# An audio tower on one core: expert loads and answer stores issued by SyncE instead of ScalarE, and five new order tables

## The chip, the cores and the metric

The kernel runs on one NeuronCore of a Trainium2 chip. The core has five engines with an instruction queue each: TensorE (PE), VectorE (DVE), ScalarE (ACT), GpSimd (POOL) and SyncE (SP), which only issues DMAs here. They run independently and meet at semaphores. An instruction that waits for a semaphore holds up all that stands behind it on its own engine. The metric is the device time of one launch in microseconds (us), lower is better. The kernel before took 8656.89 us, the median of three runs (8655.72 to 8659.45).

## The reference, cut to what matters

The input is 32 signals of 80,000 samples. Each becomes 626 tokens of 128 numbers (a DCT of frames of 128 samples), and each token array passes four stages:

```
h = dct(frames(x))                                  # 626 tokens x 128
h = h + bidirectional_mamba(layernorm(h))           # stage 1
h = h + moe_ffn(layernorm(h))                       # stage 2: 8 experts, each token takes 2
h = h + window_attention(layernorm(h))              # stage 3
h = h + pattern_ffn(layernorm(h))                   # stage 4: top 64 of 512, top 128 of 256, top 64 of 512
```

Stage 2 in the reference computes all eight experts and keeps two per token:

```
raw = softmax(flat_x @ gate_w + gate_b)
top_w, top_idx = top_k(raw, 2)
hh = gelu(einsum('td,edh->teh', flat_x, w1) + b1)
expert_out = einsum('teh,ehd->ted', hh, w2) + b2
combined = einsum('ted,te->td', expert_out, gate_output)
```

## The kernel before, in words

**Pipeline over signals.** A hardware loop runs over b. In each pass, stage 1 works on signal b, stage 2 on b-1, stage 3 on b-2 and stage 4 on b-3 (`STAGE_LAG`). With 32 signals there are 29 passes in the loop, three shortened ones unrolled before it and three after.

**What sets the order.** Each engine has one Python generator per stage, cut into pieces by `yield`. A string of digits per engine (`PE_ORDER`, `ACT_ORDER`, `DVE_ORDER`, `POOL_ORDER`, `SP_ORDER`) says from which stage the next piece is taken. So the order on an engine is fixed when the program is built, and at run time it goes strictly in that order.

**Stage 1.** PE projects the tokens in 20 half units into `pS` (L553): in each of two directions two of 48 columns, four `xs` units, all six of four taps, and four `zs` units of one tap. ACT applies Silu to each (L835 to L843), and PE may be at most two half units ahead of ACT. With half unit 8 PE also transposes the decays, and ACT copies them to `dAT` (L833). SP stores them to DRAM (L307) and reads them back as twelve broadcast tiles `ab` in a ring of four (L316). For each of twelve chunks DVE scans such a tile (L1051), and multiplies it into the PE product of the chunk (L1059, L1062, which wait for `mix_ps`).

**Stage 2.** DVE ranks the tokens by expert and fills `tile_e`, the expert of each of 17 tiles of 128 rows (L1125), and `slot`, each row's place. POOL scatters the rows to DRAM by ten indirect DMAs (L432). ACT reads `tile_e` into registers (`expert_of_tiles`, L341) and issues the load of the weights of the first three tiles (578 KB each, L875, ring of three), later one more load per tile, and a store of the answers for each two tiles (L881). SP loads the routed rows (L329): the first two groups at once, behind the scatter. PE turns the rows (L650), multiplies by W1 (L662), ACT applies Gelu (L895), PE multiplies by W2 (L673). POOL gathers the answers (L440).

**Stage 4.** DVE finds the largest 64 or 128 values by rounds of MAX8 (L1201) and MATCH_REPLACE8 (L1203), eight values per round. The first group of tiles (three tiles of 512 columns) and then the second (two tiles of 512) go through eight rounds each.

`u2T`, the transposed input of the gate, shares its memory with `hid`.

Of the kernel before, what the change touches and what calls it, by code (L numbers as in the profile page):

```python
# [13 lines left out]
P = 128  # L14
# [4 lines left out]
W = TILES * P  # L19
# [15 lines left out]
E = 8  # L35
KB = 4
MT = 2 * TILES + E - 1
GROUPS = (MT + 3) // 4
# [31 lines left out]
for _name, _n in SETUP:  # L70
# [24 lines left out]
PE_ORDER = ("14444143432231313111213111111113111111111111111142122211114111111111111111111111111111111111111142441111"  # L95
            "111241112111111122441143224212221221222442424244442424224244242244224222444444343433")
ACT_ORDER = ("44441133234132111131141131211111111111111111121112411111111111112121141114441212412143122424122141244342"
             "2124224422442244442444232242424424242242222444433")
DVE_ORDER = ("34241442421411124444444444411111111111111114111141141414444444444444444444443444444441444444144444444344"
             "4444444444434343342")  # L100
POOL_ORDER = ("321121143113133333323314")


SP_ORDER = ("1121113111111322244")
# [30 lines left out]
def audio_tower(nc, NB, consts_d, setup_d, x_d, out_d, rows_d, experts_d, routed_d, answers_d):  # L135
    ctx = ExitStack()
    with ctx:
        def sb(name, shape, dt=F32):
            return ctx.enter_context(nc.sbuf_tensor(name, shape, dt))
# [69 lines left out]
        un = sb("un", [P, TILES, P])  # L209
        chosen = sb("chosen", [P, TILES + 1, E])  # L210
# [11 lines left out]
        u2T = hid[:].rearrange("p k j t -> p (k j t)")[:, 0:W]  # L222
# [64 lines left out]
        def tiles_of(p):  # L287

            return min(2, MT - 2 * p)
# [29 lines left out]
        def sp_stage2(sp, b):  # L319

            for g in range(GROUPS):
                n = min(4, MT - 4 * g)
                if g < 2:
                    sp.wait_ge(scattered.s, scattered(b, 160))
                    sp.wait_ge(G["moe_done"].s, G["moe_done"](b, 0))
                else:
                    yield
                    sp.wait_ge(G["tile_done"].s, G["tile_done"](b, 4 * (g - 2) + 2))
                sp.dma_start(rows[:, g % 2 * 4:g % 2 * 4 + n, :],  # L329
                             routed_d[4 * g * P:(4 * g + n) * P, :].rearrange("(t p) d -> p t d", p=P)).then_inc(G[f"rows{g % 2}"].s, 16)  # L330

# [7 lines left out]
        def expert_of_tiles():  # L339

            loads, found = nc.values_load_multi_w_load_instructions(tile_e[0:1, 0:MT], engines=[mybir.EngineType.Activation], min_val=0, max_val=E - 1)  # L341
            return found
# [514 lines left out]
        def act_stage2(act, b):  # L857
# [9 lines left out]
            yield  # L867

            act.wait_ge(weights_in, 64)
            act.wait_ge(G["tiles_done"].s, G["tiles_done"](b, 1))  # L870
            which = expert_of_tiles()
            act.wait_ge(G["tile_done"].s, G["tile_done"](b, 0))

            def weights(i):
                act.dma_start(expert[i % WR][:], experts_d[bass.ds(which[i], 1), :, :].rearrange("o p c -> p (o c)")).then_inc(G[f"expert{i % WR}"].s, 16)  # L875

            def answers(p):

                n = tiles_of(p)
                act.wait_ge(G["kept"].s, G["kept"](b, 2 * p + n))  # L880
                act.dma_start(answers_d[2 * p * P:(2 * p + n) * P, :].rearrange("(t p) d -> p t d", p=P),  # L881
                              turned[:, 2 * p % 4:2 * p % 4 + n, 0, :]).then_inc(G[f"y_out{p % 2}"].s, 16)

            for i in range(WR):
                weights(i)

# [11 lines left out]
            def keep(i):  # L898
# [3 lines left out]
                if i + WR < MT:  # L902
                    weights(i + WR)
                if i % 2 == 0 and i:
                    answers(i // 2 - 1)
# [13 lines left out]
            answers(PAIRS - 1)  # L919
# [472 lines left out]
```

## Time and profile before

| | |
|---|---|
| median of three runs | 8656.89 us |
| the profiled execution | 8659.45 us |
| its span, first to last instruction | 8657.7 us |
| mean granted TensorE clock | 0.737 |
| busy: DVE / PE / ACT / POOL | 87% / 74% / 34% / 34% |
| one pass in the middle of the loop (L1168 to L1168) | 259.4 us |

A busy share is taken over the whole span. A pass is read best from one repeating instruction to the next. DVE holds the largest share. In the rows below, the number in brackets at the end of a timeline row is the idle time of the engine ahead of the instruction, with what ended it; "issue" there means that nothing the profile shows was waited for. ACTq and SPq are the queues of ACT and SP: DMA issues and register instructions, which don't count as busy.

### The profile page before, as it was taken

What the parts mean: (1) busy time and instruction counts of PE and PEld (TensorE: products, weight loads), DVE (VectorE), ACT (ScalarE), POOL (GpSimd) and SP (SyncE); (2) the same over time, 40 slices, a digit from 0 to 9 for tenths busy, and PEclk for the clock granted to TensorE, in tenths of its full rate; (3) what the DMA queues carried; (4) which work ended last, traced back from release to release, by engine and by line L of the source; (5) the groups of instructions that cost most, each with busy time, mean ns of one, the idle gap of its engine ahead of it and who ended that gap; (6) DMA issues with size and microseconds to landing.
All of it is one profiled execution on the core that took longest, in us unless ns stands there. A gap on an engine that the chain in (4) does not pass through costs nothing.

```text
span 8657.7 us, 109166 instructions
## 1 busy us (share of the span) xinstructions
PE 6390.9 (74%) x31240; PEld 4747.2 (55%) x31240; DVE 7529.8 (87%) x22604; ACT 2947.9 (34%) x6444; POOL 2974.0 (34%) x3187
## 2 busy tenths in 40 slices
PE   6777778777778777777777778777778777778633
PEld 4655556555556555565555555555555555555422
DVE  3269998889998889998888999888999888999998
ACT  2233333333333333333333333333333333333311
POOL 2244333244333244333244333243333233333330
PEclk8777777776777777777786777776777786777655
DMA  2322222212222221222221222221222221222200
GB/s 69 91 75 63 62 77 73 68 61 61 62 77 73 68 61 61 62 77 75 66 62 60 62 77 76 65 63 58 62 78 74 65 63 59 62 79 73 65 6 3
DMA packets 342763, 561.43 MB, mean 65 GB/s; under 512 B 33728, under 2 KB 261792, under 8 KB 341664
## 3 DMA queue, kind: packets, MB, share of 16 engines
q10 hardware_dynamic: 152576, 357.68, 13.2%
q1 hardware_dynamic: 168992, 153.36, 6.2%
q0 software_dynamic: 20480, 41.98, 1.6%
q8 instruction: 311, 5.10, 0.2%
q14 instruction: 404, 3.31, 0.1%
HBM read 484.15 MB, written 68.74 MB: 64 GB/s over the span
## 4 chain that ended last, share of the span: by engine, by line
DVE 65%; PE 18%; issue 8%; ACTq 3%; ACT 3%; POOL 2%; DMA 1%; DVEq 0%; SPq 0%; POOLq 0%
DVE m L1201 20%; DVE work L1203 20%; PE pS L553 8%; DVE a L1203 3%; DVE ab L1051 3%; PE pM L662 2%; DVE lg L1153 2%; ACTq L341 2%; PE pM L673 2%; DVE stats L1010 2%; DVE Mt L1062 2%; DVE red L1168 1%; DMA ab<-decay_rows 1%; PE pD L783 1%; DVE Xw L1059 1%
## 5 line engine op out<-in xcount | busy, mean ns | idle before, releaser
L1203 DVE MATCH_REPLACE8 work<-m,work 128x256 f32<-128x256 f32 (+1 forms) x4192 | 2157.1, 523 | 0.0
L1201 DVE MAX8 m<-work 128x8 f32<-128x256 f32 (+1 forms) x4192 | 2014.6, 527 | 0.0
L662 PE MATMUL pM<-turned,expert 128*128 128x128 f32 x4352 | 853.5, 360 | 288.1 <-ACT turned L908 279.5
L662 PEld LDWEIGHTS pM<-turned,expert 128*128 128x128 f32 x4352 | 764.6, 264 | 424.7 <-issue 402.9
L895 ACT ACTIVATE hid<-pM,expert 128x128 f32<-128x128 f32 x2176 | 623.1, 371 | 1082.2 <-PE pM L662 1077.6
L553 PE MATMUL pS<-u_fm,wconv_s 128*128 128x315 f32 (+1 forms) x3072 | 919.6, 454 | 39.5 <-ACT Cs L837 39.5
L401 POOL TENSOR_TENSOR yg<-xs,zs 128x525 f32<-128x525 f32 (+1 forms) x256 | 195.4, 795 | 2102.0 <-ACT xs L850 2102.0
L673 PE MATMUL pM<-expert,hid 128*128 128x128 f32 x4352 | 843.1, 353 | 0.0
L450 POOL TENSOR_TENSOR lg<-lg,red 128x640 f32<-128x640 f32 x256 | 384.5, 1538 | 1275.9 <-DVE red L1159 1275.9
L673 PEld LDWEIGHTS pM<-expert,hid 128*128 128x128 f32 x4352 | 713.5, 248 | 88.9 <-issue 50.0
L553 PEld LDWEIGHTS pS<-u_fm,wconv_s 128*128 128x128 f32 (+1 forms) x3072 | 519.6, 175 | 422.2 <-issue 115.7
L778 PE MATMUL pD<-cst,a 128*128 128x128 f32 x640 | 158.1, 396 | 587.8 <-DVE a L1212 463.8
L1201 DVE MAX8 m<-a 128x8 f32<-128x512 f32 x768 | 504.8, 678 | 17.6 <-issue 16.5
L1051 DVE TENSOR_TENSOR_SCAN ab<-ab,cst 121x488 f32<-121x488 f32 x384 | 445.9, 1168 | 75.8 <-DMA ab<-decay_rows 74.9
L479 POOL TENSOR_TENSOR lg<-lg 128x640 f32<-128x640 f32 x224 | 340.4, 1545 | 405.8 <-DVE lg L1164 400.6
L778 PEld LDWEIGHTS pD<-cst,a 128*128 128x128 f32 x640 | 110.7, 203 | 649.1 <-issue 616.9
L1059 DVE TENSOR_TENSOR Xw<-pS,dts 121x256 f32<-121x256 f32 x384 | 155.9, 406 | 345.5 <-PE pS L571 345.2
L373 POOL TENSOR_TENSOR rstd<-vare,mhalf 128x5 f32<-128x5 f32 x160 | 188.3, 1177 | 707.9 <-DVE vare L1016 707.9
L553 PE MATMUL pS<-u_fm,cst 128*128 128x315 f32 x512 | 221.1, 580 | 236.4 <-ACT xs L840 234.0
L908 ACT COPY turned<-pM 128x256 f32<-128x256 f32 (+1 forms) x544 | 196.1, 360 | 582.7 <-issue 300.8
L432 POOL DMA_INDIRECT routed_rows<-un,slot x320 | 332.6, 1039 | 105.8 <-issue 105.8
L783 PE MATMUL pD<-cst,selT 128*128 128x128 f32 x1280 | 288.8, 397 | 97.6 <-ACT selT L978 96.2
(223 smaller groups left out, 13301.1 us busy)
## 6 DMA issues: line engine op xcount, KB each, us to landing
expert<-in_experts ACTq DMA_DIRECT2D x544, 578.0 KB
ab<-decay_rows SPq DMA_DIRECT2D x384, 230.7 KB
rows<-routed_rows SPq DMA_DIRECT2D x128, 256.0 KB, 3.1
answer_rows<-turned ACTq DMA_DIRECT2D x256, 128.0 KB, 3.9
x_sb<-in_x SPq DMA_DIRECT2D x32, 256.0 KB
out<-hk SPq DMA_DIRECT2D x32, 256.0 KB
routed_rows<-un,slot POOLq DMA_INDIRECT x320
rows<-answer_rows,slot POOLq DMA_INDIRECT x320
```

The lines of the kernel that those rows point to most:

```text
L432: nc.gpsimd.indirect_dma_start(routed_d, bass.IndirectOffsetOnAxis(ap=slot[:, k:k + 1], axis=0), un[:, k % TILES, :], None, bounds_check=M ...
L450: last = nc.gpsimd.tensor_tensor(lg[:, w, :], lg[:, w, :], red[:, 0, :], ALU.subtract)
L479: last = nc.gpsimd.tensor_tensor(lg[:, w, :], lg[:, w, :], lg[:, w + n, :], ALU.add)
L553: last = nc.tensor.matmul(pS[0:rows, 512 * (n % 3):512 * (n % 3) + HQ], wt, tap(d, i, half * HQ, HQ), start=(j == 0), stop=(j == len(block ...
L662: last = nc.tensor.matmul(pM[:, bank(i) + j * P:bank(i) + (j + 1) * P], w1_of(i, j), turned[:, (i + 2) % 4, 1, :], start=True, stop=True)
L673: last = nc.tensor.matmul(at, hid[:, i % 2, j, :], w2_of(i, j), start=False, stop=(j == KB - 1))
L778: last = nc.tensor.transpose(pD[:, j * P:(j + 1) * P], a1[:, t, j * P:(j + 1) * P], ident)
L783: last = nc.tensor.matmul(pD[:, 512:512 + P], selT[:, j * P:(j + 1) * P], c("op")[:, j * P:(j + 1) * P], start=(j == 0), stop=(j == 3))
L895: last = nc.scalar.activation(hid[:, i % 2, j, :], pM[:, at:at + P], ACT.Gelu, bias=b1_of(i, j))
L1051: nc.vector.tensor_tensor_scan(decays, decays, c("scan_src", WIN), 0.0, ALU.mult, ALU.add).then_inc(G["scanned"].s, 1)
L1201: link(nc.vector.max(m[i], now[i]), len(tiles) - 1)
L1203: link(nc.vector.match_replace(work[i], m[i], now[i], GONE), len(tiles) - 1 if r or firsts is None else 0)
```

## The change

SP now reads `tile_e` into its registers, and issues the expert loads and the answer stores as well as the routed rows. ACT issues no DMA any more. `u2T` gets memory of its own. All five order strings are new.

```diff
-SP_ORDER = ("1121113111111322244")
+SP_ORDER = ("1122111311111132222222222222222222222222244")
...
+        u2T = sb("u2T", [P, W])
...
-        u2T = hid[:].rearrange("p k j t -> p (k j t)")[:, 0:W]
...
+            sp.wait_ge(weights_in, 64)
+            sp.wait_ge(G["tiles_done"].s, G["tiles_done"](b, 1))
+            which = expert_of_tiles(sp)
+
+            def weights(i):
+                sp.wait_ge(G["tile_done"].s, G["tile_done"](b, max(i + 1 - WR, 0)))
+                sp.dma_start(expert[i % WR][:], experts_d[bass.ds(which[i], 1), :, :].rearrange("o p c -> p (o c)")).then_inc(G[f"expert{i % WR}"].s, 16)
...
+            for i in range(WR):
+                weights(i)
+            yield
+
+            sp.wait_ge(scattered.s, scattered(b, 160))
+            sp.wait_ge(G["moe_done"].s, G["moe_done"](b, 0))
+            routed(0)
+            routed(1)
+            for i in range(MT):
+                if i + WR < MT:
+                    yield
+                    weights(i + WR)
+                if i % 4 == 1 and i // 4 + 2 < GROUPS:
+                    yield
+                    routed(i // 4 + 2)
+                if i % 2 == 1 or i == MT - 1:
+                    yield
+                    answers(i // 2)
...
-            loads, found = nc.values_load_multi_w_load_instructions(tile_e[0:1, 0:MT], engines=[mybir.EngineType.Activation], min_val=0, max_val=E - 1)
+            loads, found = nc.values_load_multi_w_load_instructions(tile_e[0:1, 0:MT], engines=[mybir.EngineType.SP], min_val=0, max_val=E - 1)
...
-            act.wait_ge(weights_in, 64)
-            act.wait_ge(G["tiles_done"].s, G["tiles_done"](b, 1))
-            which = expert_of_tiles()
-            act.wait_ge(G["tile_done"].s, G["tile_done"](b, 0))
...
-            for i in range(WR):
-                weights(i)
...
-                if i + WR < MT:
-                    weights(i + WR)
-                if i % 2 == 0 and i:
-                    answers(i // 2 - 1)
```

**SP, from the store of the decays to the first broadcast tiles.** Before (`expert` are the weight buffers, `rows` the routed rows, `ab` the broadcast decays):

```order
L307 DMA decay_rows<-dAT 48x122 [waits scanned]
L324 ISA
L329 DMA rows<-routed_rows 128x4x128 [waits moe_done,scattered] x2
L309 ISA
L316 DMA ab<-decay_rows 121x488 [waits m_done,dA_out]
L316 DMA ab<-decay_rows 121x488 [waits m_done] x3
```

The same place now:

```order
L307 DMA decay_rows<-dAT 48x122 [waits scanned]
L372 TENSOR_LOAD tile_e [waits tiles_done,weights_in]
L372 ISA x34
L326 ISA
L327 ISA [waits tile_done]
L327 DMA expert<-in_experts 128x1156
L327 ISA [waits tile_done]
L327 DMA expert<-in_experts 128x1156
L327 ISA [waits tile_done]
L327 DMA expert<-in_experts 128x1156
L348 ISA
L334 DMA rows<-routed_rows 128x4x128 [waits moe_done,scattered]
```

The register reads and three weight loads stand between the store of the decays and the two row loads; the `ab` loads follow these as before.

**DVE, from the gate's logits to the time step.** `lgt` and `sm` belong to the gate, `dtw` to the time step, `work` and `a` are the round of the first group. Before:

```order
L1097 TENSOR_TENSOR lgt<-lgt,sm 128x40
L1201 MAX m<-work 128x8 x2
L1201 MAX m<-a 128x8
L1203 MATCH_REPLACE work<-m,work 128x512 x2
L1203 MATCH_REPLACE a<-m,a 128x512
L1100 TENSOR_REDUCE sm<-lgt 128x5
```

Now:

```order
L1103 TENSOR_TENSOR lgt<-lgt,sm 128x40
L1106 TENSOR_REDUCE sm<-lgt 128x5
L1107 RECIPROCAL sm<-sm 128x5
L1108 TENSOR_TENSOR lgt<-lgt,sm 128x40
L1110 MAX top<-lgt 128x8 x5
```

The round between the two halves of the gate has gone behind the time step's first instructions.

**DVE, the first scans.** `ab` are the decays, `Xw` the first product of a chunk. Before:

```order
L1203 MATCH_REPLACE work<-m,work 128x512 x2
L1049 ISA
L1051 SCALAR_TENSOR_TENSOR ab<-ab,cst 121x488 x2
L1058 ISA
L1059 TENSOR_TENSOR Xw<-pS,dts 121x256
```

Now, from the end of the first group's selection:

```order
L1218 SCALAR_TENSOR_TENSOR a<-a 128x512
L1055 ISA
L1057 SCALAR_TENSOR_TENSOR ab<-ab,cst 121x488
L1234 REGISTER_ALU
L1200 MEMSET tick 128x1
L1207 MAX m<-a 128x8 x2
L1209 MATCH_REPLACE work<-m,a 128x512 x2
L1057 SCALAR_TENSOR_TENSOR ab<-ab,cst 121x488
```

Before, both scans stood behind seven rounds of the second group. Now the first stands ahead of all its rounds, the second behind one, and three more rounds follow before `Xw`.

## Rows read from the trace of the kernel before

**Rows 1.** Busy time in five passes of 259.4 us, summed.

```profile
sum 1297.10, PE 987.16 PEld 735.80 DVE 1174.13 ACT 462.04 POOL 463.29; mean PE 197.43 PEld 147.16 DVE 234.83 ACT 92.41 POOL 92.66
```

**Rows 2.** Waits of DVE in these passes: total us, times, longest.

```profile
DVE Xw L1059 <- PE pS L571: 54.4, 5, 11.0
DVE h L1137 <- POOL hk L487: 24.3, 5, 4.9
```

**Rows 3.** A wait of ACT over the whole span: total us, times, longest.

```profile
ACT xs L840 <- issue: 350.5, 31, 11.5
```

**Rows 4.** Timeline of ACT around the reads: start, us, instruction, idle ahead.

```profile
3945.43 0.52 ACT L840 ACTIVATE xs<-pS,cst 128x315 f32<-128x315 f32 x1
3955.69 1.38 ACTq L875 DMA_DIRECT2D expert<-in_experts  x3
3957.48 1.35 ACT L840 ACTIVATE xs<-pS,cst 128x315 f32<-128x315 f32 x3 [11.53 <-issue]
3961.83 0.24 ACT L833 COPY dAT<-pS 48x105 f32<-48x105 f32 x1 [0.83 <-PE pS L553]
```

**Rows 5.** Register reads in this pass: ns min/median/max, first and last start.

```profile
L341 ACTq FUSED_REGOPS  x17: 3/147/700, 3945.3 to 3954.8; - x17
L341 ACTq TENSOR_LOAD <-tile_e x1: 1277/1277/1277, 3944.0 to 3944.0; - x1
```

**Rows 6.** The same instructions in the last pass but two.

```profile
L341 ACTq FUSED_REGOPS  x17: 147/147/158, 8083.3 to 8086.9; - x17
L341 ACTq TENSOR_LOAD <-tile_e x1: 1257/1257/1257, 8082.0 to 8082.0; - x1
```

**Rows 7.** Timeline of DVE in the same pass.

```profile
3924.90 0.20 DVE L1097 TENSOR_TENSOR lgt<-lgt,sm 128x40 f32<-128x40 f32 x1
3928.78 0.18 DVE L1100 TENSOR_REDUCE sm<-lgt 128x5 f32<-128x40 f32 x1
3937.45 0.21 DVE L1042 SCALAR_TENSOR_TENSOR dtA<-dts,cst 121x48 f32<-121x48 f32 x1
3953.81 0.06 DVE L1194 MEMSET tick<- 128x1 f32 x1 [0.15 <-DVE a L1212]
3971.36 2.23 DVE L1051 TENSOR_TENSOR_SCAN ab<-ab,cst 121x488 f32<-121x488 f32 x2
3984.64 0.42 DVE L1059 TENSOR_TENSOR Xw<-pS,dts 121x256 f32<-121x256 f32 x1 [11.04 <-PE pS L571]
```

**Rows 8.** Timeline of ACT at the head of the pass.

```profile
3923.03 0.70 ACT L810 COPY u_fm<-pS 128x640 f32<-128x640 f32 x1
3924.08 1.28 ACT L863 ACT_TABLE_LOAD   x1
3939.66 0.52 ACT L835 ACTIVATE Bw<-pS,cst 16x315 f32<-16x315 f32 x1
```

**Rows 9.** Timeline of PE; it records each product of the program twice.

```profile
3939.05 4.41 PE L553 MATMUL pS<-u_fm,wconv_s 128*128 128x315 f32 x16
3973.07 2.05 PE L662 MATMUL pM<-turned,expert 128*128 128x128 f32 x16 [0.25 <-ACT turned L913]
3980.94 2.29 PE L553 MATMUL pS<-u_fm,cst 128*128 128x315 f32 x8
```

**Rows 10.** Timeline of SP's queue.

```profile
3962.19 0.33 SPq L307 DMA_DIRECT2D decay_rows<-dAT  x1
3962.72 0.94 SPq L329 DMA_DIRECT2D rows<-routed_rows  x2
3963.84 22.09 SPq L316 DMA_DIRECT2D ab<-decay_rows  x5
```

**Rows 11.** Stretches: us, busy of PE, PEld, DVE, ACT, POOL; clock, DMA share, GB/s.

```profile
3955.50:3962.50 7.00, 4.44 (x9) 2.62 (x9) 7.00 (x17) 2.79 (x7) 0.00 (x0) 0.50 0.68 255
3962.50:3966.50 4.00, 4.00 (x13) 1.67 (x13) 4.00 (x12) 1.28 (x3) 0.00 (x0) 0.83 0.73 164
3953.50:3958.00 4.50, 0.00 (x0) 0.00 (x0) 4.35 (x12) 0.52 (x2) 1.00 (x1) 0.51 0.34 105
```

More of the change, by code:

```diff
@@ L91 @@
 )
[L95 to L99, printed above, removed]
+PE_ORDER = ("14444413333232413111121111111111111111111111114211211121111111111111141111111121111111111111211111411111"
+            "111111111141412241221122324243224422222222224424442444442222442422424244444444343433")
+ACT_ORDER = ("44441133433231241111111111111111111111111111111121111141111111212111131114412214141221142222342234422224"
+             "222244422243442444444444222424422242244422444433")
+DVE_ORDER = ("43241442214111244441441444111111111114111111111114444444441441444434444444444444444444444434444444444444"
              "4444444444434343342")
-POOL_ORDER = ("321121143113133333323314")
-SP_ORDER = ("1121113111111322244")
+POOL_ORDER = ("432121111113333333323314")
+SP_ORDER = ("1122111311111132222222222222222222222222244")
 def merged(order, *stages):
@@ L319, in sp_stage2, with routed @@
         def sp_stage2(sp, b):
-            for g in range(GROUPS):
-                n = min(4, MT - 4 * g)
[L323 to L327, printed above, removed]
+            sp.wait_ge(weights_in, 64)
[4 more added lines that the diff above has]
+                sp.dma_start(expert[i % WR][:], experts_d[bass.ds(which[i], 1), :, :].rearrange("o p c -> p (o c)")).then_inc(G[f"expert{i % WR}"].s, 16)
+            def routed(g):
+                n = min(4, MT - 4 * g)
+                if g >= 2:
                     sp.wait_ge(G["tile_done"].s, G["tile_done"](b, 4 * (g - 2) + 2))
@@ L330, in sp_stage2, with answers @@
                              routed_d[4 * g * P:(4 * g + n) * P, :].rearrange("(t p) d -> p t d", p=P)).then_inc(G[f"rows{g % 2}"].s, 16)
+            def answers(p):
+                n = tiles_of(p)
+                sp.wait_ge(G["kept"].s, G["kept"](b, 2 * p + n))
+                sp.dma_start(answers_d[2 * p * P:(2 * p + n) * P, :].rearrange("(t p) d -> p t d", p=P),
+                             turned[:, 2 * p % 4:2 * p % 4 + n, 0, :]).then_inc(G[f"y_out{p % 2}"].s, 16)
+            for i in range(WR):
[15 more added lines that the diff above has]
+                    answers(i // 2)
         def sp_stage4(sp, b):
@@ L337, in sp_stage4, with expert_of_tiles @@
             yield
-        def expert_of_tiles():
-            loads, found = nc.values_load_multi_w_load_instructions(tile_e[0:1, 0:MT], engines=[mybir.EngineType.Activation], min_val=0, max_val=E - 1)
+        def expert_of_tiles(sp):
+            loads, found = nc.values_load_multi_w_load_instructions(tile_e[0:1, 0:MT], engines=[mybir.EngineType.SP], min_val=0, max_val=E - 1)
             return found
@@ L865, in act_stage2 @@
             nc.scalar.activation(lgt[:, 1], lgt[:, 1], ACT.Exp).then_inc(G["gate_exp"].s, 1)
-            yield
-            act.wait_ge(weights_in, 64)
-            act.wait_ge(G["tiles_done"].s, G["tiles_done"](b, 1))
-            which = expert_of_tiles()
-            act.wait_ge(G["tile_done"].s, G["tile_done"](b, 0))
[L874 to L882, printed above, removed]
-            for i in range(WR):
-                weights(i)
             def gelu(i):
@@ L918, in act_stage2 @@
             yield from keep(MT - 1)
-            answers(PAIRS - 1)
         def act_stage3(act, b):
```

## The prediction

> **What bounds the kernel now.** I read the page's busy shares first, then one pass of the loop, then what DVE waits for in it, and followed the longest wait back. DVE is busy 1174.13 us in five passes of 259.4 us together [rows 1], 234.8 us per pass, and 24.6 us idle. So a pass costs DVE's work plus DVE's waits, and an edit counts only by what it does to these waits, as long as DVE's work stays as it is (it does: the same instructions, moved). The largest wait is 54.4 us in five passes [rows 2], about 11 us each, for PE's product of the first chunk (`Xw`, L1059). The reader should see it in the pass from 3886 us on: DVE ends its scans, and starts `Xw` at 3984.64 after 11.04 us idle [rows 7]. The next is 24.3 us in five passes for POOL's copy at the end of a pass [rows 2], which the order strings leave where it was.
>
> Why PE is late shows on ACT. Between two Silus, at 3945.43 and 3957.48, ACT is idle 11.53 us with "issue" as the cause, and the first expert load leaves at 3955.69 [rows 4]. In the gap stand the register reads: the load of `tile_e` at 3944.0, 17 register operations up to 3954.8 [rows 5]. ACT's queue is in order, so the Silus stand behind them, PE may not run more than two half units ahead, and it sits too. This happens in 31 passes, 350.5 us in all [rows 3].
>
> **The change part by part.** Work by the dates of that pass.
>
> *Taken from ACT.* The 11.53 us gap goes, with 17 loads and 9 stores per pass. Of the latter I count nothing: ACT is busy 92.4 of 259.4 us [rows 1], and DVE shows no wait for it later in the pass.
>
> *DVE's head.* The second half of the gate now follows the first at once. Before, a round of three tiles (3924.90 plus 0.20, to 3928.78, 3.7 us) [rows 7] hid the exponential between them. Now DVE waits for it. ACT must first copy `u_fm`, which ended at 3923.7 [rows 8] and comes about 1.5 us later, since PE does one more pattern product and the gate ahead of its input. Then come the table load of 1.28 us [rows 8] and the exponential, 0.3: DVE goes on at 3926.9 instead of 3925.0, a new wait of 1.9 us. Bounds: 0.5, if the copies are not later, and 3.0, if they are late by twice that. The round moves behind the time step's start, so `dtA` (3937.45 [rows 7]) comes 3.7 less 1.9 earlier, at 3935.6.
>
> *The projections.* The first Silu followed `dtA` by 2.2 us, with 0.5 for another activation in between (3939.66 [rows 8]); now it starts at 3937.4, and the pattern Gelu with two table loads that stood after it is gone. Half unit 1 is through ACT at 3938.4 to 3939.4. PE starts half unit 3 at 3938.5. A half unit of four taps costs 4.41/2 = 2.2 us, one of one tap 2.29/4 = 0.57 [rows 9]. Three and three of them and the transpose end at 3947.1, and `dAT` is there at 3947.4 instead of 3962.07 [rows 4]. So far the change gives 14.6 us.
>
> *SP.* These 14.6 us are not DVE's to keep. SP stores the decays at 3947.5, and only then reads `tile_e`: its values come with the rank step right behind `dtA`, ten us earlier, but the read stands behind the store. What the reads cost on SP no row shows. On ACT they took 3944.0 to 3955.69, 11.7 us to the first load [rows 4, 5]; in a late pass 8082.0 to about 8087.2, 5.2 us [rows 6]: 1.26 for the load and 17 pairs at 0.22. In the slow case the operations reach 700 ns, in the fast one 158. I take 5.3: SP has nothing else to do, and its issues in [rows 10] follow one another without such gaps. The other end, 11.7, I keep for the range. So the first expert load leaves at 3953.3. The three loads (1.73 MB) left at 3955.69 and were in by 3962.5, while 255 GB/s moved over 7 us [rows 11]: 6.4 us. They are in at 3959.7. The row loads are issued 1.8 us after the first expert load and the `ab` loads behind them, on the same queue. With 0.5 MB of rows 1.7 us more, and `ab0` 1.5 more (the 164 GB/s stretch of [rows 11] moves 656 KB in 4 us, rows and first `ab`), the rows are in at 3961.4 and `ab0` at 3962.9. Before, `ab0` was issued at 3963.84 [rows 10], and nobody waited: DVE came to it at 3971.36 [rows 7].
>
> The Trainium skill's page "DMA: Bandwidth & Descriptors", section "Issuing engines are not separate DMA queues", says that DMAs of all issuing engines interleave on the same 16 DMA engines, so that another issuer saves issue time alone. By that rule the move to SP would cost the transfers nothing. Its section "Two DMAs through the same engine are not ordered" says that descriptors within one queue start in order, and by this the rows and `ab0` stand behind 1.73 MB that were on another queue before. My sum goes by the second; the first is the rival "no queueing" below.
>
> *DVE meets `ab0`.* The first scan now stands right behind the selection of the first group, and DVE is there at 3953.81 [rows 7] plus 1.9 = 3955.7. It waits 7.2 us. Then a scan (1.1), four rounds of two tiles (2.5 each; seven of them fill 3953.81 to 3971.36 [rows 7]) and a scan: ready for `Xw` at 3975.1. Before, seven rounds stood ahead of it; three of them, 7.5 us, are now done later and change nothing in the sum.
>
> *PE meets the rows.* PE turns the first rows before three four-tap half units are done. It gets there at 3955.2 and idles 6 us to 3961.4. Then 6.6 us for the three, 1.0 for the first tile's products (2.05 for two [rows 9]), 2.3 for four one-tap units, and 1.4 from the last of them to `Xw` (3983.2 to 3984.64 [rows 7, 9]). After an idle stretch the granted clock stood at 0.5 until PE had worked again for some 5 us [rows 11]; at half speed for 5.5 us it loses 2.7. Sum 3975.4. Bounds: nothing lost, or twice that.
>
> *The sum.* Waits of DVE up to `Xw`: 1.9 + 7.2 + 0.3 = 9.4 us against 11.04. Gain 1.64 us per pass, times 31: 51 us. The rest of the pass I cost at nothing: the same DVE work, the ring of four `ab` as before, and the rounds of the 256 wide tiles between the chunks and whatever stage 2's tiles may delay on ACT and PE. The profiled execution took 8659.45 us, 1.75 over its span, and the median 2.6 less. 8659.45 - 51 = 8608, on the median's footing **8606 us**.
>
> **The rivals.**
>
> *Slow reads on SP.* The reads stall on SP as on ACT, 11.7 us instead of 5.3. Then the expert loads, the rows and `ab0` all come 6.4 us later; DVE waits 13.6 us at the first scan, right behind the selection where it has no cover, and PE is late by as much. 9.4 + 6.4 = 15.8 us of waits, 4.8 more than before, times 31 is 148: 8657 + 148 = 8805. It is slower than before from 6.9 us of reads on. For it: 31 of 32 passes on ACT were slow. Against: the one fast pass, and SP's idle queue.
>
> *No queueing.* The rows and `ab0` come through beside the experts. Both would be in some 4.5 us earlier, bounded by the row issue at 3955.1, and DVE's waits would be near 5.2: 5.8 less, times 31: 8477. For it: before, the rows needed nothing of the expert queue, and the mean rate of 255 GB/s [rows 11] may leave room. Against: it is one queue now, with three loads put in first.
>
> *A wash.* The head costs 3 us instead of 1.9 and the clock takes its full toll, or the order strings bring a small wait among the chunks, which follow one another more closely now. Then the handoff moves and nothing else: 8657.
>
> The change not doing what it says is no rival: ACT's reads are gone from its queue.
>
> **How the numbers follow.** Forecast 0.42 (own range 8530 to 8685), slow reads 0.28, wash 0.17, no queueing 0.13. The range must reach far into the rivals of both signs: 8515 to 8815. What a measurement here can tell is about 0.2%, 17 us, or 0.55 us per pass. Faster: most of the forecast and no queueing, 0.49. Same: part of the wash and of the forecast, 0.18. Slower: slow reads and the rest, 0.33.
>
> **What would show it.** ACT's 11.53 us "issue" gap must be gone. `dAT` should be copied some 22 us after the gate's first half (L1097 before) instead of 36.9 [rows 4, 7]. SP's time from TENSOR_LOAD to its first expert load is 5.3 (forecast) or 11.7 (slow reads). DVE's longest wait should be the first scan's, for the DMA of `ab`, 7 us; if it is for `Xw` on PE, the rows or the clock were mis-sized; if there is none, there was no queueing. The gate's wait should be 1.9. A pass should take 257.8 us, and I am wrong in kind if waits arise behind the chunks, or if the end of the pass grows.

## The result, and the profile after

The changed kernel took 8796.02 us in the median of four runs (8783.76 to 8805.42), against 8656.31 us: ratio 1.0163, interval 1.0145 to 1.018. It is slower by 140 us, 4.5 us in each of 31 passes. Its profiled execution took 8713.84 us, some 80 us less than its other runs. So that trace can explain 54 us (8713.84 against 8659.45), and what the other executions add had to be found in a second profile.

The busy times of the changed kernel, over the span and then summed over five passes from one L1174 to the sixth (3647.7 to 4953.6 us), to be held against [rows 1]:

```profile
PE 6334.4 (73%) x31240; PEld 4645.0 (53%) x31240; DVE 7611.2 (87%) x22604; ACT 2746.7 (32%) x6293; POOL 2970.7 (34%) x3187
...
sum 1305.90, PE 980.83 PEld 719.98 DVE 1187.59 ACT 428.80 POOL 462.46; mean PE 196.17 PEld 144.00 DVE 237.52 ACT 85.76 POOL 92.49
```

A pass takes 261.2 us instead of 259.4. DVE's waits fell from 24.6 to 23.7 us, the way that was forecast (by 1.64 us). But DVE is busy 237.5 us instead of 234.8, with the same instructions: 2.7 us per pass, 83 us over 31 passes. The waits of DVE in these passes (total us, times, longest), to be held against [rows 2]:

```profile
DVE ab L1057 <- DMA ab<-decay_rows: 44.9, 9, 9.1
...
DVE sm L1106 <- ACT lgt L896: 6.7, 5, 3.5
...
DVE Xw L1065 <- PE pS L602: 1.2, 3, 0.7
```

The wait for PE's product of the first chunk is gone, and a wait for `ab`, nearly as long, stands in its place. The dates of one pass, DVE, ACT, SP's queue and PE mixed, against [rows 4, 7, 10]:

```profile
3945.61 0.20 DVE L1103 TENSOR_TENSOR lgt<-lgt,sm 128x40 f32<-128x40 f32 x1
...
3966.06 0.24 ACT L864 COPY dAT<-pS 48x105 f32<-48x105 f32 x1 [0.21 <-PE pS L584]
...
3966.42 0.33 SPq L307 DMA_DIRECT2D decay_rows<-dAT  x1
...
3972.91 1.41 SPq L327 DMA_DIRECT2D expert<-in_experts  x3
...
3974.50 1.09 SPq L334 DMA_DIRECT2D rows<-routed_rows  x2
...
3975.78 1.75 SPq L316 DMA_DIRECT2D ab<-decay_rows  x3
...
3981.06 0.48 PE L681 MATMUL pM<-cst,rows 128*128 128x128 f32 x1 [6.88 <-DMA rows<-routed_rows]
...
3983.10 1.18 DVE L1057 TENSOR_TENSOR_SCAN ab<-ab,cst 121x488 f32<-121x488 f32 x1 [8.35 <-DMA ab<-decay_rows]
...
3995.30 0.42 DVE L1065 TENSOR_TENSOR Xw<-pS,dts 121x256 f32<-121x256 f32 x1
```

`dAT` is copied 20.5 us after the gate's first half (L1103), as against 36.9 before. The store leaves at once, then comes a hole of 6.5 us for the register reads, then the experts, the rows and `ab` in one queue. DVE stands at its first scan for 8.35 us.

**Where the 2.7 us of work come from.** One group holds them. Durations are ns, minimum/median/maximum; the changed kernel first, then the kernel before:

```profile
L1247 DVE SCALAR_TENSOR_TENSOR a<-work,a x160: 404/623/1645, 687.6 to 8646.2; 128x256 f32<-128x256 f32 x160
```

```profile
L1241 DVE SCALAR_TENSOR_TENSOR a<-work,a x160: 404/413/1560, 674.4 to 8591.8; 128x256 f32<-128x256 f32 x160
```

It ends the selection over the tiles of 256 columns in stage 4, with three and two instructions per pass, each of 0.41 us in nearly all of the kernel before. In the changed kernel three of the five take longer. What POOL and DVE do there:

```profile
4069.36 1.54 POOL L481 TENSOR_TENSOR lg<-lg,red 128x640 f32<-128x640 f32 x1 [14.11 <-DVE red L1165]
...
4079.82 1.53 POOL L481 TENSOR_TENSOR lg<-lg,red 128x640 f32<-128x640 f32 x1
...
4080.00 1.63 DVE L1247 SCALAR_TENSOR_TENSOR a<-work,a 128x256 f32<-128x256 f32 x1
...
4081.79 0.42 DVE L1247 SCALAR_TENSOR_TENSOR a<-work,a 128x256 f32<-128x256 f32 x1
...
4082.34 0.41 DVE L1247 SCALAR_TENSOR_TENSOR a<-work,a 128x256 f32<-128x256 f32 x1
...
4108.06 3.21 POOL L510 TENSOR_TENSOR lg<-lg 128x640 f32<-128x640 f32 x2 [5.55 <-DVE lg L1170]
...
4109.26 0.62 DVE L1247 SCALAR_TENSOR_TENSOR a<-work,a 128x256 f32<-128x256 f32 x1
...
4110.00 1.55 DVE L1247 SCALAR_TENSOR_TENSOR a<-work,a 128x256 f32<-128x256 f32 x1
```

At 4080.00 POOL has just begun the last of eight sums on `lg` (4079.82, 1.53 us). DVE's instruction ends 0.28 us behind it, and its two neighbours, with POOL idle, take 0.42 and 0.41. The same happens at 4109.26 and 4110.00 under L510, and 0.28 us is the distance in all 93 slow ones of the run, three in each of 31 passes. The excess is 1.22 + 0.21 + 1.14 = 2.57 us per pass. L1247 reads two operands from SBUF, and so does the sum on POOL. Between them DVE ran MAX8 and MATCH_REPLACE8 beside POOL all the time, and those kept their 0.41 us. The Trainium skill's page "SBUF — State Buffer", section "SBUF: two separate sides", says that a VectorE operation with two SBUF inputs and a GpSimd operation that reads SBUF hold one port pair in turn, each for its whole instruction. The trace agrees: DVE's instruction ends 0.28 us behind POOL's each time, and the two with POOL idle take 0.42 and 0.41 us. The run without the overlap follows below.

The kernel before had shown it once. The maximum of 1560 ns above is in a shortened pass at the end, where the same two instructions meet POOL's sums:

```profile
8394.95 3.22 POOL L456 TENSOR_TENSOR red<-lg 128x640 f32<-128x640 f32 x2 [4.58 <-ACT lg L938]
...
8395.50 1.27 DVE L1241 SCALAR_TENSOR_TENSOR a<-work,a 128x256 f32<-128x256 f32 x1
...
8396.89 1.56 DVE L1241 SCALAR_TENSOR_TENSOR a<-work,a 128x256 f32<-128x256 f32 x1
```

**Where the other runs lose 80 us more.** The second profile of the same kernel took 8808.04 us, 12 us over the median of the other four. Its five passes from 3691.9 to 5011.7 us take 264.0 us each, with DVE busy as long as in the first:

```profile
sum 1319.80, PE 971.71 PEld 711.50 DVE 1187.60 ACT 429.30 POOL 463.14; mean PE 971.71 PEld 711.50 DVE 1187.60 ACT 429.30 POOL 463.14
...
DVE ab L1057 <- DMA ab<-decay_rows: 62.6, 8, 12.6
```

```profile
4017.82 0.33 SPq L307 DMA_DIRECT2D decay_rows<-dAT  x1
...
4026.20 1.41 SPq L327 DMA_DIRECT2D expert<-in_experts  x3
...
4036.83 1.17 DVE L1057 TENSOR_TENSOR_SCAN ab<-ab,cst 121x488 f32<-121x488 f32 x1 [12.63 <-DMA ab<-decay_rows]
```

From the store to the first expert load it is 8.4 us here instead of 6.5. Over 22 passes in the middle, from the start of TENSOR_LOAD to the start of the first expert load, the trace gives 6.1 us in every pass of the first profile, and 8.1 us on average in the second (6.1 to 9.4). The register operations show why. The rows below are from the source view, the first profile and then the second:

```profile
L372 SPq FUSED_REGOPS  x544: 147/147/181, 173.7 to 8135.2; - x182
```

```profile
L372 SPq FUSED_REGOPS  x544: 3/147/1398, 178.6 to 8229.3; - x182
```

The median is 147 ns in both. The maximum is 181 ns in one and 1398 ns in the other: the reads stall on SP too, in nearly every pass, mostly for some 0.7 us at a time. The DVE wait at the scan grows from 8.7 to 12.3 us on average, by 3.6 us. The reads account for 2.0 of them. Another 1.1 come from ACT: `dAT` is copied 12.4 us behind `dtA` on average, against 11.3 in the first profile. ACT stands idle for 2.16 us ahead of the copy in the pass shown, where it was 0.21 before.

### The profile page after: what moved, and what is told of

The parts are those of the page before. It is cut to its first block, busy times and chain, and to the rows that moved or that the text cites. A ratio compares the mean times of both kernels' runs of the same rounds, so it can differ in the third digit from the quotient of the medians.

```text
span 8712.0 us, 109604 instructions
## 1 busy us (share of the span) xinstructions
PE 6334.4 (73%) x31240; PEld 4645.0 (53%) x31240; DVE 7611.2 (87%) x22604; ACT 2746.7 (32%) x6293; POOL 2970.7 (34%) x3187
## 4 chain that ended last, share of the span: by engine, by line
DVE 62%; PE 18%; issue 7%; DMA 4%; ACT 3%; SPq 2%; POOL 2%; DVEq 0%; ACTq 0%; POOLq 0%
DVE work L1209 20%; DVE m L1207 20%; PE pS L584 6%; DVE a L1209 3%; DVE lg L1159 2%; DMA ab<-decay_rows 2%; DMA rows<-routed_rows 2%; DVE a L1247 2%; SPq L372 2%; DVE red L1174 1%; PE pS L618 1%; DVE ab L1057 1%; DVE stats L1016 1%; DVE lg L1170 1%; PE pD L780 1%
## 5 line engine op out<-in xcount | busy, mean ns | idle before, releaser
L584 PE MATMUL pS<-u_fm,wconv_s 128*128 128x315 f32 (+1 forms) x3072 | 970.0, 472 | 24.6 <-ACT Cs L868 24.6
L693 PE MATMUL pM<-turned,expert 128*128 128x128 f32 x4352 | 797.6, 341 | 251.5 <-ACT turned L915 209.6
L693 PEld LDWEIGHTS pM<-turned,expert 128*128 128x128 f32 x4352 | 717.0, 246 | 393.2 <-issue 314.2
L584 PEld LDWEIGHTS pS<-u_fm,wconv_s 128*128 128x128 f32 (+1 forms) x3072 | 542.0, 183 | 391.5 <-issue 137.5
L790 PE MATMUL pD<-cst,a 128*128 128x128 f32 x320 | 105.2, 431 | 514.1 <-DVE rsum L1249 456.7
L809 PE MATMUL pD<-cst,a 128*128 128x128 f32 x640 | 174.1, 427 | 399.5 <-DVE a L1218 269.5
L510 POOL TENSOR_TENSOR lg<-lg 128x640 f32<-128x640 f32 x224 | 350.8, 1589 | 177.0 <-DVE lg L1170 171.9
L790 PEld LDWEIGHTS pD<-cst,a 128*128 128x128 f32 x320 | 50.5, 207 | 673.3 <-DVE rsum L1249 518.5
L984 ACT COPY selT<-pD 128x512 f32<-128x512 f32 x160 | 93.6, 585 | 970.8 <-PE pD L809 970.8
L814 PE MATMUL pD<-cst,selT 128*128 128x128 f32 x1280 | 317.2, 425 | 95.5 <-ACT selT L984 95.5
L471 POOL DMA_INDIRECT rows<-answer_rows,slot x320 | 324.4, 1014 | 105.5 <-issue 105.5
L814 PEld LDWEIGHTS pD<-cst,selT 128*128 128x128 f32 x1280 | 272.7, 315 | 156.3 <-ACT selT L984 156.3
```

The costliest lines, as they stand in the source:

```text
L471: nc.gpsimd.indirect_dma_start(rows[:, k, :], None, answers_d, bass.IndirectOffsetOnAxis(ap=slot[:, k:k + 1], axis=0), bounds_check=MT * P ...
L510: last = nc.gpsimd.tensor_tensor(lg[:, w, :], lg[:, w, :], lg[:, w + n, :], ALU.add)
L584: last = nc.tensor.matmul(pS[0:rows, 512 * (n % 3):512 * (n % 3) + HQ], wt, tap(d, i, half * HQ, HQ), start=(j == 0), stop=(j == len(block ...
L693: last = nc.tensor.matmul(pM[:, bank(i) + j * P:bank(i) + (j + 1) * P], w1_of(i, j), turned[:, (i + 2) % 4, 1, :], start=True, stop=True)
L814: last = nc.tensor.matmul(pD[:, 512:512 + P], selT[:, j * P:(j + 1) * P], c("op")[:, j * P:(j + 1) * P], start=(j == 0), stop=(j == 3))
```

## The experiments

Each was timed against the kernel before on the same chip. "New orders" are the changed kernel's strings, "old" the ones before.

**The changed kernel again.** No edit.

> The changed kernel once more, for the spread of its runs. Its profiled execution took 8713.8 us, its four timed ones 8783.8 to 8805.4. Theory: the passes of the loop come in two kinds, 259.3 us and 262 to 266 us, by the granted TensorE clock around the gate (0.91 at 3930 to 3950 us in a short pass, 0.70 at 4191 to 4211 us in a long one), and the timed runs had nearly all passes of the long kind. Then the profile of any run lies at 259.3 plus 4 to 5 us for each long pass: with all 29 long 8790 to 8810, and its time is explained by their number. Rival: a profiled execution of this kernel is always near 8714 and a timed one near 8796, with the same number of long passes (8 or 9 of 29).

Measured 8821.0 us, ratio 1.0189 (1.0176 to 1.0203). The time lies 11 us above the first theory's range (the profiled execution, 8808.0 us, inside it), and its cause falls, as does the rival: this time the profiled execution was as slow as the timed ones, so profiling as such doesn't make it fast, and the passes are long (262 to 268 us) without the gate's wait that marked the long ones of the first trace: in the five passes it is 1.8 us in all, against 6.7. What grew is the wait for `ab`. I had taken a wait at the gate, 3 us longer in the passes with the lower granted clock, for the whole.

**L1247 away from POOL.** In DVE's string two pieces of stage 3 move:

```diff
-...41444434444444444444444444444434444444...
+...41444344444444444444444444444444434444...
```

> Two pieces of stage 3 move in DVE's order, so that no a2 selection (L1247, two inputs in SBUF) stands beside POOL's sums on lg: the maximum over lg one round earlier, the weighting (L1170) behind the second group's two selections. Theory: each of three of the five L1247 waits for the POOL operation that runs (1.63, 0.62 and 1.55 us against 0.42), 2.57 us per pass that count as DVE busy. Then L1247 falls to 0.41 to 0.43 us each, DVE's busy time by 80 us to 7531, and the kernel by 31 times 2.6 us, 80 us: 8716 us timed (ratio to the kernel before 1.007). Rival (the transfers set the pass): DVE is early and waits 2.6 us longer at the first scan; 8796 us, ratio 1.016.

Measured 8747.2 us, ratio 1.0100 (1.0086 to 1.0115): 74 us less than the changed kernel timed beside it (8821.0). DVE is busy 7535 us, and the group reads:

```profile
L1247 DVE SCALAR_TENSOR_TENSOR a<-work,a x160: 404/414/426, 696.4 to 8679.8; 128x256 f32<-128x256 f32 x160
```

The first theory holds in place, and in size nearly (74 us for 80). The waits stayed as in the repeated run (62.6 us for `ab` in five passes), so the saved work came through in full. It also shows that L1247 was not the whole loss: without it the kernel is still 1% slower than before.

**`ab` ahead of the rows, reads ahead of the store.** SP's order alone:

```diff
-SP_ORDER = ("1122111311111132222...
+SP_ORDER = ("1211211311111132222...
```

> SP's order alone: the register reads and the first three expert loads stand ahead of the store of the decays (tile_e is written at 3956.6 us, the store leaves at 3966.4), and the first four ab loads ahead of the two row loads. Theory (the rows are next): ab0 is issued near 3968.2 and landed by 3974.8, so the first scan's wait of 8.4 us goes nearly; the rows are issued when the scatter is in, near 3973.5, and land near 3978 instead of 3981.05; PE then delivers its product 3 us earlier and DVE waits about 5 us for it at Xw (L1065). Gain 3 us per pass, 93 us: 8703 us timed, ratio 1.005. Rival (ab alone sets it): the whole 8.4 us go, 8536 us, ratio 0.986, no wait at Xw. Rival (wash): the rows land as late as now, 8796, and the 8.4 us stand at Xw.

**The same, with the rows still ahead of `ab`.**

```diff
-SP_ORDER = ("1122111311111132222...
+SP_ORDER = ("1212111311111132222...
```

> As the run before in that the reads and the three expert loads stand ahead of the store of the decays, but the rows stay ahead of the ab loads. Theory (what costs is the 6.5 us of reads and the 1.73 MB ahead of both): the rows leave when the scatter is in, near 3973.5 instead of 3974.5, and land near 3978, ab0 leaves near 3974.8 instead of 3975.8 and lands near 3980 instead of 3983.1: first scan's wait 5 us instead of 8.4, gain 3 us per pass, 8703 us timed, ratio 1.005. Rival (the scatter's end and the queue behind the rows set it): 1 us per pass, 8765 us, ratio 1.012.

Measured 8841.4 us (1.0210, 1.0197 to 1.0223) and 8638.0 us (0.9978, 0.9969 to 0.9986). All my numbers missed. Two things were common to both. The 17 reads, now beside the whole of POOL's scatter, took 12.5 and 12.7 us. And the store left 18.5 us behind `dtA`, where it was 12.7 in the repeated run. I had put that down to the reads in SP's queue, but the store follows the copy of `dAT` at once, and this copy itself is late on ACT, 18.1 us behind `dtA` instead of 12.4. It stands so in the run with the rows first (`dtA` ended at 3916.25):

```profile
3934.32 0.24 ACT L864 COPY dAT<-pS 48x105 f32<-48x105 f32 x1 [2.44 <-remote]
```

In exchange the experts were on their way 7 us earlier, and nothing but the rows or `ab` came behind the store. DVE's waits in five passes, with `ab` first and then with the rows first:

```profile
DVE Xw L1065 <- PE pS L602: 35.2, 15, 7.0
DVE ab L1057 <- DMA ab<-decay_rows: 30.8, 8, 6.6
```

```profile
DVE ab L1057 <- DMA ab<-decay_rows: 35.8, 9, 7.0
```

With `ab` first the scan still waits 6 us, because `ab` must wait for the store's landing, and the rows behind it are late for PE: 7 us at `Xw`. With the rows first there is one wait of 7 us and none for `Xw`. The place of the reads and of the three expert loads is worth 183 us, and the order of rows and `ab` 203.

**The move with the old orders.** The four strings of PE, DVE, POOL and ACT are those of the kernel before (ACT's without the piece that held the reads).

> The move of the register reads, the expert loads and the answer stores to SP, and u2T apart from hid, with the four old order strings for PE, DVE, POOL and ACT (ACT's without the one piece that held the reads) and SP's new one. Theory (the move is good, the new order strings lose its gain): ACT is not held for 11.5 us, so the decays are copied near 3950.3 us of the pass instead of 3961.8; DVE still has its seven rounds ahead of the first scan and comes to it at 3971.4 without a wait; the rows, behind the reads on SP (6 to 9 us), land near 3965.5, PE's product is there 14 us later, and DVE waits 6 us at Xw instead of 11. Gain 5 us per pass, 8505 us, ratio 0.983; DVE's busy time stays 7530. Rival (the move itself costs, by the reads and the loads ahead of the rows and ab): 8760 to 8850, ratio 1.012 or more. Rival (wash): 8657.

Measured 8653.5 us, ratio 1.0000 (0.9991 to 1.0009): the rival "wash", to the microsecond. DVE's busy time is back at 7534 us. Its waits, and PE's for the rows:

```profile
DVE Xw L1065 <- PE pS L602: 48.7, 5, 10.2
...
DVE ab L1057 <- DMA ab<-decay_rows: 5.8, 6, 1.6
```

```profile
PE pM L681 <- DMA rows<-routed_rows: 27.3, 5, 6.6
```

`dAT` comes 18.1 us after `dtA` instead of 24.4, 6.3 us earlier; PE then stands 5.5 us for rows that are behind 17 reads and three expert loads on SP. What ACT won is paid at the rows. And not all of ACT's 11.5 us were won. With no read under way on any engine, and the scatter on POOL still running (3928.89 to 3942.06), this stands between the projections:

```profile
3941.64 0.43 ACT L874 ACTIVATE zs<-pS 128x315 f32<-128x315 f32 x1 [2.40 <-remote]
...
3942.13 1.81 PE L584 MATMUL pS<-u_fm,wconv_s 128*48 128x315 f32 x3 [2.03 <-issue]
...
3943.09 0.24 ACT L864 COPY dAT<-pS 48x105 f32<-48x105 f32 x1 [1.02 <-remote]
```

ACT stands for 2.40 us ahead of this Silu, though PE's product for it was through at 3938.72, before ACT fell idle. So the stalls are not a property of register reads. PE's 2.03 us are no stall of its own, although the profile gives no cause: its next half unit may start only when that Silu is done (L575, at most two half units ahead), and it starts 0.06 us behind its end at 3942.07.

**Three reads first, fourteen later.** For the loads of the first three tiles only three values are needed:

```diff
-            which = expert_of_tiles(sp)
+            which = list(expert_of_tiles(sp, 0, WR))
...
             routed(1)
+            yield
+            which.extend(expert_of_tiles(sp, WR, MT))
...
-SP_ORDER = ("11221113...
+SP_ORDER = ("112212113...
```

> The changed kernel, with SP reading only the three values that the first three expert loads need ahead of them, and the other fourteen behind the first four ab loads. Theory (the 17 reads stand in the path; they took 6.1 us from TENSOR_LOAD to the first load in the first profile and 8.1 in the mean of the second): the stretch shrinks to 2.5 to 4.5 us, rows and ab0 leave 3 to 4 us earlier, as far as the scatter's end lets the rows go, the first scan waits 8 to 9 us instead of 12.3: 8710 us, ratio 1.006. Rival (the loads ahead in the queue cost it, not the reads): 8820, ratio 1.019.

Measured 8707.9 us, ratio 1.0056 (1.0042 to 1.0070), as forecast in sum, but not in its parts. The first scan waits 8.1 us on average, for 8 to 9 forecast, 4.2 less than in the repeated run. Three reads still took 5.8 us in the mean, since the stalls stayed; that is 2.3 us less than the 17 took there. Another 1.0 us comes from an earlier store: `dAT` is copied 11.4 us behind `dtA` here and 12.4 there. Why ACT stalls less ahead of it in this run is open, and the remaining 0.9 us were not traced.

**Three reads and the experts ahead of the store, `ab` ahead of the rows.** As the last, with `121122113...` on SP.

> As the split, with the three reads and the expert loads ahead of the store of the decays, and the first four ab loads ahead of the rows. Theory: with only three reads beside the scatter the store is not held up (it was, by the 12.5 us of 17 reads, in the run with ab first); it leaves near 3966.4 us, ab0 3.9 us behind it, and the first scan waits 0 to 1 us; the rows leave at the scatter's end, near 3973.5, and land near 3978; DVE waits 5 us at Xw. 7 us per pass less than in the repeated run of the changed kernel: 8600 us, ratio 0.993. Rival (the rows behind ab lose again what the scan gains, as in the run with ab first): 8820, ratio 1.019.

Measured 8626.7 us, ratio 0.9965 (0.9953 to 0.9977). Three reads take 1.9 us here: they begin 1.9 us ahead of the scatter and are through when it starts, and `dAT` is copied 11.5 us behind `dtA`. The scan's wait is 0.2 us, and DVE waits 28.8 us in five passes at `Xw`, 5.8 each, for 5 forecast.

**Rows first, then the reads.** SP loads the rows, and only then reads `tile_e` and loads the experts; `ab` stands behind both.

> The changed kernel, with the two row loads and then the reads and the three expert loads, so that the reads begin when POOL's scatter is over. Theory (reads are slow only while the scatter runs: 11.6 us on ACT before and 12.6 on SP in the runs that put them first, both beside it): from TENSOR_LOAD to the first load 6.0 to 6.1 us in every pass, without spread. The experts are then in later, near 3983 to 3990 us, PE's first tile waits for them and DVE at Xw: slower than the changed kernel, near 8890, ratio 1.027. Rival (the reads vary by themselves): 6 to 9.4 us again with the same spread.

**The scatter 15 us later.** As the run with reads and rows first, with 80 small sums on POOL before the scatter:

```diff
+            for i in range(80):
+                nc.gpsimd.tensor_tensor(pause[:, i:i + 1], zero1[:, 0, :], zero1[:, 0, :], ALU.add)
             for k in range(2 * TILES):
                 nc.gpsimd.indirect_dma_start(routed_d, ...
```

> As the run with all 17 reads ahead of the store of the decays, but POOL does 80 small sums (0.2 us each) into a spare tile before the scatter, so that the scatter starts some 15 us after the reads have begun instead of 1.9 us. Theory (the reads are slow because the scatter runs beside them): from TENSOR_LOAD to the first expert load 6.0 us in all passes instead of 12.0 to 13.4. Rival (they are slow at that place in the pass, by stage 1's projections on PE and ACT beside them): 12 us again. The rows come 15 us later, so the kernel is slower than in that run (8638 us), near 9000.

Both ask whether the scatter is what makes the reads slow. They took 5.9 us in all passes of the first and 5.95 (5.9 to 6.0) in the second, where the same reads at the same place took 12.7 with the scatter beside them. The register operations of two runs, the reads beside the scatter, and with the scatter late:

```profile
L372 SPq FUSED_REGOPS  x544: 3/147/726, 161.0 to 8054.8; - x182
```

```profile
L373 SPq FUSED_REGOPS  x544: 147/147/181, 162.6 to 8338.8; - x182
```

(With the rows first the maximum is 181 ns as well.) ACT's stall went with it: with the scatter late, `dAT` is copied 11.1 us behind `dtA` (ended at 4050.2) instead of 18.1, from the same orders:

```profile
4061.26 0.24 ACT L866 COPY dAT<-pS 48x105 f32<-48x105 f32 x1 [0.21 <-PE pS L586]
```

So the stalls need the scatter beside them, on SP and on ACT. But it is not enough: in the first profile of the changed kernel the scatter runs from 3958.66 to 3971.23 and the reads from 3966.9, and no register operation of that run is over 181 ns. The times were 9179.6 us (1.0594, 1.0570 to 1.0618), far over my 8890, since I had counted the late experts once and `ab` was held behind reads and experts as well; and 8921.9 us (1.0311, 1.0295 to 1.0327).

**The move, old orders, split reads.** On SP: three reads, experts, rows, store, `ab`, fourteen reads (`122112113...`).

> The move with the old order strings, and on SP three register reads and the expert loads first, then the two row loads, then the store of the decays, the first four ab loads, and the other fourteen reads behind them. In the run with the old strings alone the rows landed 6 us after PE came to them (27.3 us in five passes), because 17 reads and 1.73 MB stood ahead of them behind the store. Theory (what the move gained on ACT it lost at the rows): the rows leave when the scatter is in, about 9 us earlier, PE does not wait for them, and DVE's wait at Xw falls from 9.7 to about 4.5 us, the scan's 1.2 us goes: 5.5 us per pass, 8483 us, ratio 0.980. Rival (PE has another limit between the decays and Xw, as its own work of 22 us in the kernel before): the wait at Xw stays over 8 us, 8640, ratio 0.998.

Measured 8453.0 us, ratio 0.9768 (0.9755 to 0.9782), the fastest of all, 2.3% under the kernel before. The same pass as above, ACT, SP, PE and DVE:

```profile
3832.18 0.88 SPq L327 DMA_DIRECT2D expert<-in_experts  x2
...
3846.59 0.93 SPq L334 DMA_DIRECT2D rows<-routed_rows  x2
...
3846.85 0.23 ACT L866 COPY dAT<-pS 48x105 f32<-48x105 f32 x1
...
3847.72 0.35 SPq L307 DMA_DIRECT2D decay_rows<-dAT  x1
...
3858.54 0.38 PE L683 MATMUL pM<-cst,rows 128*128 128x128 f32 x2
...
3862.17 1.16 DVE L1059 TENSOR_TENSOR_SCAN ab<-ab,cst 121x488 f32<-121x488 f32 x1
...
3870.73 0.42 DVE L1067 TENSOR_TENSOR Xw<-pS,dts 121x256 f32<-121x256 f32 x1 [6.33 <-PE pS L604]
```

The experts leave 15.5 us ahead of the store, the rows 1.1 us ahead, and PE goes straight from its block to the rows (3858.54, no wait). DVE scans (3862.17) without a wait and waits 6.3 us at `Xw`, 27.2 in five passes against [rows 2]. Against the move with the old strings (8653.5) two things changed at once, the split of the reads and SP's order, and no run with the old strings parts them.

**New orders, split reads, L1247 free.** The sum of two edits above.

> The new order strings with three early reads and ab ahead of the rows (8626.7 us in its run), and the two pieces of stage 3 moved on DVE that freed L1247 of POOL (74 us less than the changed kernel in that run). Theory (the two causes lie in different places of the pass and add): 8550 us, ratio 0.988, DVE busy 7535. Rival (PE's product at Xw now sets the pass and takes what DVE gains): 8620, ratio 0.996.

Measured 8564.9 us, ratio 0.9900 (0.9885 to 0.9915), 62 us under the same kernel without the second edit. The causes add, nearly. The new strings are still 112 us slower than the old ones with the split, where only the order of rows, store and `ab` on SP differs besides. What in the strings costs them was not found.

**The kernel before, with its reads split on ACT.** No move: three reads where 17 stood, fourteen ahead of the copy of the first turned rows.

> The kernel before, with its own orders and ACT as the issuer, and only the register reads split: the three values for the first expert loads where all 17 stood, the other fourteen ahead of the copy of the first turned rows, where ACT idled 3.9 us. Theory (the 17 reads beside the scatter are the whole cost, on either engine, and the move is not needed): ACT's 11.5 us gap shrinks to 3.5 to 5 us, the decays are copied 6.5 to 8 us earlier, the rows leave SP at the scatter's end and are in before PE comes to them, DVE's wait at Xw falls from 11.0 to about 4 us: 8440 us, ratio 0.975. Rival (the scatter's end then holds the rows, or the fourteen late reads take ACT from PE's next half units): 4 us of the gain are lost again, 8560, ratio 0.989. Rival (the stall hits the Silus behind the reads instead): 8650.

Measured 8563.2 us, ratio 0.9893 (0.9876 to 0.9909), the first rival's number. ACT's queue:

```profile
3902.10 0.94 ACT L840 ACTIVATE xs<-pS,cst 128x315 f32<-128x315 f32 x2 [1.19 <-issue]
...
3907.76 0.52 ACT L840 ACTIVATE xs<-pS,cst 128x315 f32<-128x315 f32 x1 [4.71 <-remote]
...
3910.66 0.76 ACT L843 ACTIVATE zs<-pS 128x315 f32<-128x315 f32 x2 [2.39 <-PE pS L553]
3911.31 0.23 ACT L833 COPY dAT<-pS 48x105 f32<-48x105 f32 x1
...
3925.53 0.27 ACT L915 COPY turned<-pM 128x128 f32<-128x128 f32 x1 [5.45 <-issue]
```

The gap behind the reads is 1.19 us, but the stalls return ahead of two Silus. PE's products for them were through at 3904.5 and 3905.6, and ACT starts them at 3907.76 and 3910.66. The fourteen late reads hold the first turned rows too: PE has turned them by 3924.1, and ACT copies them at 3925.53, 1.4 us later (the rest of the 5.45 us it would have been idle anyway). `dAT` comes 5.4 us earlier than before, the wait at `Xw` falls by 2.8 us (10.9 to 8.1 on average), and half of what `dAT` gained is lost in between, 1.4 us of it at this copy. With the move and the split (8453.0) the kernel is 110 us faster than with the split alone, so the move is worth having once its reads are out of the way: with the fourteen on SP, PE doesn't wait for the first rows or their copy. SP's order differs between the two runs as well.

## The prediction, point by point

**The bound.** "A pass costs DVE's work plus DVE's waits" is true of any engine by definition; that what frees DVE shortens the pass was borne out by L1247 (74 us for 80). The half sentence behind it failed: "as long as DVE's work stays as it is (it does: the same instructions, moved)". This is the first step that failed. The same instructions took 2.7 us more per pass, 83 of the 190 us between 8606 and 8796, and the run that freed L1247 gave 74 of them back. This step alone would have turned the forecast gain of 51 us into a loss of 32, and the second one below alone into a loss of 57. The order strings moved a POOL reader and a DVE instruction with two SBUF inputs side by side. I had compared the orders engine by engine and never laid POOL beside DVE; the cost was in the trace of before, as the maximum of a group whose mean I read.

**ACT's gap** of 11.53 us is gone from the trace, as said. `dAT` was forecast 22.5 us behind the gate's first half and came after 20.5.

**The gate's wait.** Forecast 1.9 us, bounds 0.5 to 3.0. In five passes it is 6.7 us, 1.3 each, in two kinds: 0.3 in the pass shown, with a granted clock of 0.91 from 3930 to 3950 us, and 3.5 in the next, with 0.70 from 4191 to 4211.

**The reads on SP.** This is the second step that failed, a term of the sum. I took 5.3 us on the ground that "SP has nothing else to do", with 11.7 as the other end. The time from the store to the first expert load was forecast 5.8 us, and was 6.5 in the first profile and 8.4 in the second; beside the whole scatter the reads alone take 12.6. SP's idleness was no reason at all. The forecast lies near the first profile, where they took 6.1 without a stall, the rival "slow reads" has the mechanism, and the executions that count lie between the two, at 8.1 us from TENSOR_LOAD to the load. By the rival's breakeven of 6.9 they are slower than before, on this term alone. Its 8805 us is near the result by luck: it holds the reads at 11.7 us, where they took 8.1, and nothing of L1247, 83 of the 140 us over the kernel before.

**The transfers.** The three expert loads were put at 6.4 us, where the rows of before give 6.8 (3955.69 to 3962.5); the error is small. From the first expert load the rows were forecast in after 8.1 us and came after 8.15; `ab0` after 9.6, and the scan began after 10.2. The scan's wait was forecast 7.2 us. In the pass shown it is 8.35: `dAT` came 2.0 us sooner, the hole on SP and `ab0` took 1.5 longer, and DVE was there 1.7 sooner. In the second profile it is 12.3 on average.

**The sum of the waits.** Forecast 1.64 us less than before. It is 0.93 less in the first profile and 1.85 more in the second, which stands for the timed runs: 3.5 us over the forecast per pass, 108 us in 31. The first scan's wait is 5.1 us over its forecast, the gate's 1.5 under. With the 83 us of DVE's work that makes 191. The second profile lies 200 us over the forecast on its own footing (8808 against 8608), so some 9 us stay unexplained, and that the sum meets the 190 of the median so closely is chance. Of the 5.1 us at the scan the reads make 2.8 (8.1 for 5.3); the later copy of `dAT` adds 1.1 against the first profile.

**PE.** Its wait for the rows was forecast 6 us and was 7.3 (36.3 in five passes), 10.9 in the second profile; at `Xw` DVE waits 0.2, for 0.3. PE's granted clock behind its wait was 0.72 from 3981 to 3986.5 us, not the 0.5 that I had counted.

**The rivals.** "No queueing" finds nothing for it: the transfers took what one queue was forecast to take. With the rows ahead of the experts PE had them 2.9 us after their issue, behind the experts 6.8 us. A kernel with the experts on another queue was not tried. "Wash" is what the move alone does (8653.5).

**Still open.** Why the same program reads `tile_e` in 6.1 us in one execution and 8.1 in another, both beside the end of the scatter, and what of the scatter holds up the queues of SP and ACT. The runs show that the stalls go when it is moved away, and not by what they come.

## What to carry to other kernels

When orders move, a pair of engines has to be checked side by side, not each alone: look for VectorE instructions with two SBUF inputs that come to stand beside GpSimd work, and read the maximum of a group, not its mean, for what that costs. Read only as many registers as the next transfers need, and put the others where the queue idles. Moving an issue to a free engine frees the old one but puts the reads and bytes ahead of whatever that engine issued before; the move alone was worth nothing here, and 2.3% with three reads in place of 17 and SP's order arranged around them. The split of the reads alone, without the move, was worth 1.1%.

## What the hardware showed that I had not expected

An indirect scatter of ten DMAs on POOL can slow the queues of ACT and SP. Register operations of 147 ns take up to 1398 ns beside it, and 17 reads take 12.6 us instead of 5.9. ACT stood 2.40 us with PE's product ready, and copied `dAT` 18.1 us behind `dtA` instead of 11.1. The two runs with the scatter away from the reads show no register operation above 181 ns, and neither does one profile with 4 us of it. And a 128x256 SCALAR_TENSOR_TENSOR of 0.41 us took up to 1.65 us beside POOL's tensor sums, while MAX8 and MATCH_REPLACE8 beside the same sums kept their time.
